# A gated recurrence: order within a pair, and candidates moved to SBUF by ScalarE

**Profiler page.** One profiled execution on the slowest core, in us unless ns is written; L12 is line 12 of the kernel. 1 busy time (PEld: TensorE's weight loads), 2 busy tenths in 40 slices (PEclk: granted clock), 3 DMA queues, 4 the chain that ended last, 5 costly groups with the idle time before them and its releaser, 6 DMA issues.

```text
span 145.8 us, 1835 instructions; the slowest of 8 cores (144.1 to 145.8 us)
## 1 busy us (share of the span) xinstructions
PE 135.8 (93%) x588; PEld 109.4 (75%) x588; DVE 113.8 (78%) x88; ACT 80.6 (55%) x88; POOL 35.7 (24%) x40
## 2 busy tenths in 40 slices
PE   6799999999999999999999999999999999999700
PEld 2388788888888888888888888888888888888500
DVE  0332918369949958967999999999999999999980
ACT  3352849996996997998796996986300000000000
POOL 7000027003322421620703406107022022222200
PEclk9999999999999999999999999999999999999995
DMA  2999805991839949958963751734538969699996
GB/s 70 201 252 307 312 29 169 285 348 63 131 50 234 247 76 199 264 105 180 270 132 145 116 174 9 136 145 41 123 130 136 122 54 145 126 136 153 118 120 204
DMA packets 6489, 22.81 MB, mean 156 GB/s; under 512 B 976, under 2 KB 976, under 8 KB 5584
## 3 DMA queue, kind: packets, MB, share of 16 engines
q0 software_dynamic: 3024, 14.22, 54.4%
q1 hardware_dynamic: 3456, 8.48, 17.6%
HBM read 14.77 MB, written 7.93 MB: 156 GB/s over the span
## 4 chain that ended last, share of the span: by engine, by line
PE 88%; DVE 3%; DMA 3%; issue 2%; ACT 1%; DVEq 0%; ACTq 0%
PE logits L565 26%; PE logits L563 26%; PE logits L564 26%; PE logits L534 10%; DMA x_tile<-x_rows_dram 3%; DVE retain L459 2%; DVE retain L444 1%; DVE retain L467 1%; ACT wg_high L298 0%; ACT x_high L281 0%; DVEq L465 0%; DVEq L464 0%; DVEq L457 0%; DVEq L439 0%; DVEq L436 0%
## 5 line engine op out<-in xcount | busy, mean ns | idle before, releaser
L565 PE MATMUL logits<-x_high,wg_low 128*128 128x512 f32 x108 | 42.0, 389 | 0.0
L563 PE MATMUL logits<-x_high,wg_high 128*128 128x512 f32 x108 | 42.0, 389 | 0.0
L564 PE MATMUL logits<-x_low,wg_high 128*128 128x512 f32 x108 | 42.0, 389 | 0.0
L563 PE MATMUL logits<-x_high,wc_high 128*128 128x512 f32 x64 | 24.9, 389 | 0.0
L564 PE MATMUL logits<-x_low,wc_high 128*128 128x512 f32 x64 | 24.9, 389 | 0.0
L565 PE MATMUL logits<-x_high,wc_low 128*128 128x512 f32 x64 | 24.9, 389 | 0.0
L411 DVE TENSOR_TENSOR_SCAN state<-retain,start_at 128x1032 f32<-128x1032 f32 x8 | 18.5, 2306 | 8.2 <-ACT retain L323 8.2
L563 PEld LDWEIGHTS logits<-x_high,wg_high 128*128 128x128 f32 x108 | 20.3, 188 | 4.3 <-issue 0.2
L565 PEld LDWEIGHTS logits<-x_high,wg_low 128*128 128x128 f32 x108 | 20.3, 188 | 4.3
L564 PEld LDWEIGHTS logits<-x_low,wg_high 128*128 128x128 f32 x108 | 20.3, 188 | 4.2
L243 POOL DMA_DIRECT2D state<-x_rows_dram x8 | 6.9, 864 | 53.4 <-DVE state L411 53.4
(11 more groups left out here) (44 smaller groups left out, 158.6 us busy)
## 6 DMA issues: line engine op xcount, KB each, us to landing
state<-x_rows_dram POOLq DMA_DIRECT2D x8, 516.0 KB, 6.3
out_dram<-state SPq DMA_DIRECT2D x7, 516.0 KB, 2.6
out_dram<-state POOLq DMA_DIRECT2D x4, 516.0 KB, 6.6
weight<-w_gates_dram SPq DMA_DIRECT2D x8, 256.0 KB, 8.7
x_high<-x_dram POOLq DMA_DIRECT2D x2, 1024.0 KB, 8.8
x_low<-x_dram POOLq DMA_DIRECT2D x2, 1024.0 KB, 10.1
out_dram<-retain POOLq DMA_DIRECT2D x3, 516.0 KB, 6.4
x_tile<-x_rows_dram SPq DMA_DIRECT2D x4, 258.0 KB, 8.5
```

The lines of the kernel that those rows point to most:

```text
L563: nc.tensor.matmul(bank[:, :], high, xh, start=c == 0, stop=False)
L564: nc.tensor.matmul(bank[:, :], high, xl, start=False, stop=False)
L565: done = nc.tensor.matmul(bank[:, :], low, xh, start=False, stop=c == KC - 1)
```

**Starting point.**

| what | value |
|---|---|
| time, median of 3 runs | 147.85 us (147.62 to 165.47) |
| time of the profiled execution | 147.63 us |
| its span on the slowest core | 145.8 us (144.1 to 145.8 over the cores) |
| TensorE matmuls busy | 135.8 us, 93% |
| VectorE busy | 113.8 us, 78% |
| ScalarE busy | 80.6 us, 55% |
| granted TensorE clock, mean by core | 0.985 to 0.991 of full speed |
| share of TensorE in the chain that ended last | 88% |

**Computes.**

```python
forget_gate = sigmoid(x @ W_f.T + b_f)
input_gate = sigmoid(x @ W_i.T + b_i)
gate_sum = forget_gate + input_gate + EPS
forget_norm = forget_gate / gate_sum
input_norm = input_gate / gate_sum
candidate = x @ W_h.T + b_h
new_info = input_norm * candidate
log_cumprod = cumsum(log(forget_norm + EPS), axis=1)
scaling = exp(log_cumprod[:, -1:, :] - padded[:, :-1, :])   # padded: a zero row, then log_cumprod
hidden = cumsum(scaling * new_info, axis=1) + exp(log_cumprod) * cond[:, None, :]
out = x + hidden
```

**Modification.** Within a pair, VectorE runs both scans, then the sum of the next pair's gates, then the multiplication of the scaling into the weight. ScalarE makes the padded copy `retain` of pair k, and for the first pairs the negated copy of late data, ahead of the sigmoids of pair k+1. The split of the second group of x goes behind the first pair's sigmoids. The candidate weights are now the second of the three late loads, and the last group of x the third. ScalarE adds the bias to the candidates of pairs 0 to 6 and writes them into `x_tile` in SBUF, which frees their PSUM bank; VectorE multiplies a pair at once. The last pair is still multiplied from PSUM, unit by unit. Pair 6 is now added to its base on VectorE and stored directly, instead of by an adding DMA.

```diff
-LATE_W = 2
+LATE_W = 1
+LATE_GROUP = {2: 0, 3: 2}
...
+        def biased(k):
+            return x_tile[:, 2 * (k % 2) : 2 * (k % 2) + 2, 0:TOK]
...
+            def bias_candidate(k, j):
+                u = 2 * k + j
+                act.wait_ge(logits_ready, place[u, CAND] + 1)
+                if k < 2:
+                    act.wait_ge(x_low_ready, KC)
+                else:
+                    act.wait_ge(cand_gated, k - 1)
+                nc.scalar.activation(
+                    biased(k)[:, j, :], bank_of(u, CAND)[:, :], ACT.Identity, bias=bias[:, CAND, u % HC : u % HC + 1]
+                ).then_inc(cand_biased, 1)
...
-            split_second()
             gates(0, 0)
             gates(0, 1)
+            split_second()
             load_log()
             recip(0)
             for k in range(PAIRS - 1):
                 load_sigmoid()
+                retained(k)
+                if k < LATE:
+                    take_high(k)
                 gates(k + 1, 0)
-                retained(k)
                 gates(k + 1, 1)
                 load_log()
                 recip(k + 1)
-                if k < LATE:
-                    take_high(k)
             retained(last)
+            for k in range(last):
+                for j in range(2):
+                    bias_candidate(k, j)
...
+            def gate_pair(k):
+                dve.wait_ge(weight_ready, k + 1)
+                dve.wait_ge(cand_biased, 2 * k + 2)
+                info_slot_freed(k)
+                nc.vector.tensor_tensor(
+                    info_of(k).rearrange("p j (b s) -> p j b s", s=PAD)[:, :, :, 1:PAD], biased(k).rearrange("p j (b s) -> p j b s", s=TIME),
+                    weight[:, k, :, :].rearrange("p j (b s) -> p j b s", s=TIME), ALU.mult,
+                ).then_inc(cand_gated, 1)
...
+            def finish_near():
+                dve.wait_ge(info_summed, near + 1)
+                dve.wait_ge(x_added[near], 16)
+                t = flat(info_of(near))
+                nc.vector.tensor_tensor(t, t, flat(state[:, near % 2, :, :]), ALU.add).then_inc(near_ready, 1)
...
-            second_low()
             sum_gates(0)
+            second_low()
             for k in range(PAIRS):
                 norm_forget(k)
                 norm_input(k)
-                if k >= 1:
-                    weigh(k - 1)
                 decay_base(k)
+                decay_left(k)
                 if k < last:
                     sum_gates(k + 1)
-                    decay_left(k)
-            result(0)
-            decay_left(last)
-            result(1)
-            weigh(last)
-            for k in range(2, last):
+                weigh(k)
+            for k in range(last):
                 result(k)
+            finish_near()
             for j in range(2):
-                gate_candidate(last, j)
+                gate_last(j)
                 sum_last(j)
                 finish_last(j)
...
                 if kind == CAND:
-                    pe.wait_ge(cand_gated, u + 1)
+                    pe.wait_ge(cand_biased, u + 1)
```

More of the change, by code:

```diff
@@ L93, in build @@
         x_added = [sem(f"x_added{k}") for k in range(PAIRS)]
-        base_stored = [sem(f"base_stored{k}") for k in range(PAIRS - 1)]
-        info_added = [sem(f"info_added{k}") for k in range(PAIRS - 1)]
+        base_stored = [sem(f"base_stored{k}") for k in range(PAIRS - 2)]
+        info_added = [sem(f"info_added{k}") for k in range(PAIRS - 2)]
+        near_stored = sem("near_stored")
         last_stored = [sem(f"last_stored{j}") for j in range(2)]
@@ L113, in build @@
         weight_ready = sem("weight_ready")
+        cand_biased = sem("cand_biased")
         cand_gated = sem("cand_gated")
         info_summed = sem("info_summed")
+        near_ready = sem("near_ready")
         last_ready = sem("last_ready")
         last = PAIRS - 1
+        near = last - 1
         last_g, last_q = divmod(last, GROUP_PAIRS)
@@ L168, in late @@
                 return w_cand, flat(wc_high[:, :, :]), flat(wc_low[:, :, :])
-            return x[n], flat(x_high[:, 2 + n, :, :]), flat(x_low[:, 2 + n, :, :])
+            g = 2 if n == 0 else 3
+            return x[g - 2], flat(x_high[:, g, :, :]), flat(x_low[:, g, :, :])
         SPLITS = [0, KC] + list(range(1, KC)) + list(range(KC + 1, W_CHUNKS))
@@ L202, in _ @@
             sp.dma_start(cond[:, :, :], cond_in).then_inc(cond_loaded, 16)
-            for k in range(last):
+            for k in range(near):
                 store_base(k)
+            g, q = divmod(near, GROUP_PAIRS)
+            sp.wait_ge(near_ready, 1)
+            sp.dma_start(out[g, :, 2 * q : 2 * q + 2, :], info_of(near)).then_inc(near_stored, 16)
             for j in range(2):
@@ L209, in _ @@
                 ).then_inc(last_stored[j], 16)
-            for k in range(last):
+            for k in range(near):
                 sp.wait_ge(base_stored[k], 16)
                 sp.wait_ge(info_added[k], 16)
+            sp.wait_ge(near_stored, 16)
             for j in range(2):
@@ L431, in weigh, with info_slot_freed @@
                 nc.vector.tensor_tensor(t, t, padded(total[:, k % 2, :, :]), ALU.mult).then_inc(weight_ready, 1)
[L433 to L436, removed]
+            def info_slot_freed(k):
                 if k >= 4:
@@ L443, in gate_candidate, with gate_last @@
                     dve.wait_ge(left_ready, PAIRS)
+            def gate_pair(k):
[6 more added lines that the diff above has]
+                ).then_inc(cand_gated, 1)
+            def gate_last(j):
+                u = 2 * last + j
+                dve.wait_ge(weight_ready, last + 1)
+                dve.wait_ge(logits_ready, place[u, CAND] + 1)
+                if j == 0:
+                    info_slot_freed(last)
                 nc.vector.scalar_tensor_tensor(
-                    behind_pads(info_of(k)[:, j, :]), steps(bank_of(u, CAND)[:, :]),
-                    bias[:, CAND, u % HC : u % HC + 1], steps(weight[:, k, j, :]), ALU.add, ALU.mult,
+                    behind_pads(info_of(last)[:, j, :]), steps(bank_of(u, CAND)[:, :]),
+                    bias[:, CAND, u % HC : u % HC + 1], steps(weight[:, last, j, :]), ALU.add, ALU.mult,
                 ).then_inc(cand_gated, 1)
             def sum_info(k):
-                dve.wait_ge(cand_gated, 2 * k + 2)
+                dve.wait_ge(cand_gated, k + 1)
                 t = flat(info_of(k))
@@ L456, in sum_last @@
             def sum_last(j):
-                dve.wait_ge(cand_gated, 2 * last + j + 1)
+                dve.wait_ge(cand_gated, last + j + 1)
                 t = info_of(last)[:, j, :]
@@ L469, in result @@
             def result(k):
-                gate_candidate(k, 0)
-                gate_candidate(k, 1)
+                gate_pair(k)
                 sum_info(k)
@@ L579, in _ @@
                 if u > HC and u % HC == 0 and kind == FORGET:
-                    pe.wait_ge(low_added[u // HC - 2], 16)
+                    pe.wait_ge(low_added[LATE_GROUP[u // HC]], 16)
                 project(u, kind, begin=1 if n < 8 else 0)
@@ L591, in program @@
         nc,
-        dram("x", (LATE_W, P, KC * TOK)),
+        dram("x", (GROUPS - 2, P, KC * TOK)),
         dram("x_rows", (GROUPS, P, KC, ROW)),
@@ L607 @@
     rows = np.pad(xs, [(0, 0)] * 5 + [(1, 0)]).reshape(CORES, GROUPS, P, KC, ROW)
-    late = np.ascontiguousarray(xs[:, 2:]).reshape(CORES, LATE_W, P, KC * TOK)
+    late = np.ascontiguousarray(xs[:, 2:]).reshape(CORES, GROUPS - 2, P, KC * TOK)
     gates = np.stack([np.asarray(L0_cond_W_f), np.asarray(L0_cond_W_i)])
```

**Effect.** The edit cost 1.1% of the run time.

The kernel took 149.65 us (149.15 for the lowest) against 147.85 us before. The ratio of the two is 1.0106, 95% interval 1.0074 to 1.0138: about 1.6 us slower. Both kernels also had executions of 165 to 168 us, in which some cores ran at a lower clock; the ratio leaves these out.

A forecast was written before the change was run, and what follows sets the result against it. The prediction took TensorE to bound the kernel. Unit 14's multiplication at about 137.9 us, then 5.8 us to the last addition and 3.5 us of store, gave a span of about 147.2 us; predicted time 149.1 us, range 148.0 to 150.4.

The forecast's parts named there:

- TensorE's last matmul doesn't move: End of TensorE's projections: no matmul is removed, so the last one should still end near 137.6 us.
- pair 6 sets the tail: VectorE's tail: pair 6's product starts at about 133.0 us, so unit 14's multiplication begins at about 137.9 instead of 136.48.
- VectorE's time for a pair: Gate phase: two scans, three elementwise passes, exposed logarithm and exponential take about 10.6 us with hand-overs.
- 1 us of slack before pair 6: End of the gate phase: VectorE would be ready about 1 us before pair 6.
- a longer period: Gate phase: a pair taking a little over about 10.6 us on VectorE would delay the tail further; no size given.
- the saving of VectorE work on earlier pairs is lost: Before the tail: VectorE's saved work gains nothing, since pair 6 waits for TensorE.
- the addition of pair 6 costs the end 1.4 us: VectorE's tail: adding pair 6's base, 1.2 us and 0.2 of hand-over, is new on the path; span 1.4 us more.
- the last store takes 3.5 us as before: End of the kernel: the last store takes the remaining 3.5 us of the span, unchanged.
- its strongest case to the other side: Tail: VectorE's lead finishes pair 6 early, last stores meet an emptier DMA queue; about 147.3 us, no slower than before.
- the sum of 149.1 us: Whole kernel: predicted time 149.1 us, with a span of about 147.2 us, 1.4 us more than before.

**Why the prediction was right in its number and wrong in its cause.**

**The measured cause.** The kernel became 1.06% slower because VectorE now sums the next pair's gates behind both scans. In the late pairs, logarithm and exponential on ScalarE then run beside only 1.2 us of VectorE work, a pair takes 10.95 us instead of 9.68, and VectorE, which works from the first candidate product to its last addition with no rest but hand-overs of 0.17 us, comes to the last units later. With the new order alone (candidates still read from PSUM, pair 6, the second-last, still added by a DMA), the kernel took 1.0234 times as long as before; with the same order, but the sum put back between the scans, 0.9999. That exchange of two lines moved the first product of the last pair (unit 14) from 138.78 to 135.99 us. It does not help every pair: in the first three, where ScalarE also converts late data, a pair takes 10.77 to 10.95 us with the late sum and 11.4 to 11.55 us with the early one.

**The whole change, as a sum.** By the medians of the cores, from the kernel before to the new order alone the last addition on VectorE ends 2.7 us later (141.88 to 144.57 us), and the time from there to the end grows by 0.5 us (3.54 to 4.05). Moving the candidates to SBUF and multiplying a pair at once takes 1.4 us off (to 143.13 us) and leaves 0.2 us more to the end (4.23). The addition of pair 6 on VectorE puts 1.5 us on (to 144.62 us) and takes 1.7 us off the time from there to the end (to 2.52 us), since no adding DMA is then in the way of the last stores. The sum is 1.7 us, beside the 1.6 us of the times. The ratios of the three kernels go the same way, 1.0234, 1.0153 and 1.0106; the intervals of the last two overlap.

**The prediction held that TensorE's last matmul doesn't move: right.** It starts at 137.22 us before and 137.24 after.

**The prediction held that pair 6 sets the tail, starting at 133.0 us when ScalarE has moved its second unit: this step failed.** The release was right: the move ends at 133.0 us. But VectorE came to it only at 134.08 us. The term that was mis-sized is VectorE's time for a pair: it was put at about 10.6 us, with 1 us of slack before pair 6, and measured 10.95 us in five of the seven steps from pair to pair and 10.77 in the first two. That is 2.1 us more in all, so that the slack became a lag of 1.05 us. The 10.6 us had no term for VectorE's wait for ScalarE's copy `retain`, which measured 0.28 us in each of the first two pairs and 0.46 us in the later ones. The prediction had named a longer period as a possible delay, and left it out of its sum. It had also read the loss as pair 6's wait and its addition; the runs put it in the order.

**The prediction held that the saving of VectorE work on earlier pairs is lost: wrong.** As VectorE never waited for pair 6, its saving counted: from the first product to unit 14 it is 26.00 us with candidates read from PSUM unit by unit and 24.71 us with pairs from SBUF (both with pair 6 added by DMA), 1.3 us. One product of a pair from SBUF takes 1.20 us, two of a unit each from PSUM 1.38 us, and seven times this difference is the 1.3 us. The Trainium skill, "VectorE: DVE Perf Modes", section "The perf-mode tier table", gives `tensor_tensor` on fp32 in SBUF and any fp32 operand in PSUM the same 1x rate. The gain here, far from a factor of two, does not contradict that, though the product from PSUM is a `scalar_tensor_tensor`, which that table doesn't list.

**The prediction held that the addition of pair 6 costs the end 1.4 us: right in size, wrong as a loss.** VectorE paid 1.4 to 1.5 us in both settings. But as the only change to the kernel before, the addition on VectorE cost nothing, 0.9994; and the kernel after with the adding DMA put back was not faster, 1.0153 beside 1.0106.

**The prediction held that the last store takes 3.5 us as before: wrong.** It took 2.5 us by the median of the cores. The prediction had this only in its strongest case to the other side, an emptier DMA queue. VectorE's lag of 1.05 us and this gain of 1.0 us nearly cancel, so the sum of 149.1 us came close to the measured 149.65 by luck.

**What stays open.** With the sum between the scans the kernel after still took 1.0052 times as long as before. Its trace shows VectorE waiting 1.80 us for ScalarE's move of pair 6; a kernel that takes pair 6 from PSUM, as it does pair 7, wasn't run, so that this wait is the whole remainder is argued, not shown.

**What to carry to other kernels.**

Where two engines hand work back and forth, put the instruction that releases the other engine ahead of the longest work that doesn't need its answer: in the last four pairs the 1.2 us sum ahead of a 2.3 us scan hid logarithm and exponential, and behind it each of these pairs took 1.2 us longer. Look at each stretch by itself: in the first three pairs the inputs of that sum were late, and putting it first cost about 0.6 us a pair. Here an engine at 78% busy set the end beside one at 93%, because it had a last stretch without rest; look in its timeline for idle time before the end, and in the chain for "issue" pieces that another view shows as work. An addition moved from a DMA onto the engine at the end of the path can be free, if the DMA was in the way of the last store.

**What the runs showed that was not expected.**

A store of 258 KB at the very end took longer in every kernel in which an adding DMA of 516 KB was still on its way. Without one, the two last stores landed in a median of 2.5 us (kernel after, profiled core); with one, 4.3 us in the kernel before and 5.9 us in the kernel after with pair 6 added by DMA. The spread is wide: the new order with the early sum, also with an adding DMA, had 3.2 us on its profiled core. By the medians of the cores, the time from VectorE's last addition to the end is 2.47 to 2.76 us in the three kernels without that DMA and 3.54 to 4.23 us in the four with it. The adding DMAs themselves took a median of 6.4 us in the kernel before and 9.2 us in the kernel after with pair 6 added by DMA. The Trainium skill, "DMA: Bandwidth & Descriptors", section "Issuing engines are not separate DMA queues", says that transfers issued by different engines run on the same 16 DMA engines and interleave; these landing times agree with that, but no run here shows the engines shared. Why the adding DMA took 9.2 us in one kernel and 6.4 us in the other was not tested.
